# Starting one octet's token work a step sooner, and reordering TensorE at the end of an octet, in a fused vision-tower kernel

## The diff under test

The second half of `embed` ends at step 5 in place of 6, the adding of positions moves from steps 5 and 6 to steps 4 and 5, z is made at step 6 in place of 7, and ACT takes up z at step 7 in place of step 0 of the next octet. The rest of the chain moves one step with it. At an octet's end PE now spreads the next octet's step 3 and makes its C before the last `add_states`; before, both stood at the head of the next octet, behind it. The mean-square product now precedes the surplus product in step 1, the surplus goes to bank 7 in place of bank 6, and B is copied before the square in place of after it. The 14 warm-up matmuls ahead of the loop are left out.

```diff
                         if after:
                             pe.wait_ge(s_bcact, x)
+                            if not (isinstance(x, int) and x < 2):
+                                pe.wait_ge(s_cu, x - 1)
...
                 if part == 3:
                     pe.wait_ge(s_sq, x + 1)
-                    if not (isinstance(x, int) and x == 0):
-                        pe.wait_ge(s_cu, x)
...
             def surplus(o, next_states):
                 pe.wait_ge(s_cbr, o + 1)
                 if next_states:
-                    pe.wait_ge(s_sp, o * 6 + 10)
-                nc.tensor.matmul(bank(6, 128, W), minus_eighth[:, :], cb_rows[:, :], start=True,
+                    pe.wait_ge(s_bcact, o + 2)
+                nc.tensor.matmul(bank(7, 128, W), minus_eighth[:, :], cb_rows[:, :], start=True,
                                  stop=True).then_inc(s_cbp, 1)
...
                 for m in range(STEPS):
-                    if m == 0:
-                        c_product(o, par)
-                    if m + AHEAD < STEPS or next_states:
+                    if m and (m + AHEAD < STEPS or next_states):
                         pe.wait_ge(s_v, o * STEPS + m + AHEAD)
                         if m + AHEAD == STEPS:
                             pe.wait_ge(s_u, o + 2)
                         spread_u((par + (m + AHEAD) // STEPS) % 2, (m + AHEAD) % STEPS)
+                    if next_states and m in PROJECT_A:
+                        project(o + 1, 1 - par, PROJECT_A[m])
                     if m == 1:
                         surplus(o, next_states)
-                    if next_states and m in PROJECT_A:
-                        project(o + 1, 1 - par, PROJECT_A[m])
                     if next_tokens and m in EMBED_A:
                         embed(o + 2, par, uses + 1, *EMBED_A[m])
                     if m:
                         add_states(o, par, m - 1)
-                    if next_states and m in PROJECT_B:
-                        project(o + 1, 1 - par, PROJECT_B[m])
                     if next_tokens and m in EMBED_B:
                         embed(o + 2, par, uses + 1, *EMBED_B[m])
-                    if next_tokens and m == STEPS - 1:
+                    if next_tokens and m == 6:
                         project(o + 2, par, 0)
+                if next_states:
+                    pe.wait_ge(s_v, (o + 1) * STEPS + AHEAD)
+                    spread_u(1 - par, AHEAD)
+                    c_product(o + 1, 1 - par)
                 add_states(o, par, STEPS - 1)
 
-            PROJECT_A, PROJECT_B = {1: 2, 2: 3}, {}
-            EMBED_A, EMBED_B = {4: (3, 5), 5: (7, 9), 6: (10, 12)}, {3: (0, 3), 4: (5, 7), 5: (9, 10)}
+            PROJECT_A = {0: 2, 1: 3}
+            EMBED_A, EMBED_B = {3: (3, 5), 4: (5, 7), 5: (9, 12)}, {2: (0, 3), 4: (7, 9)}
...
-            warm(14)
             pe.wait_ge(s_u, 1)
             pe.wait_ge(s_bias, 1)
-            for m in range(AHEAD):
+            for m in range(AHEAD + 1):
                 if m:
                     pe.wait_ge(s_v, m)
                 spread_u(0, m)
+            c_product(0, 0)
...
                 if part == 1:
                     act.wait_ge(s_sp, x * 6 + 5)
                     fn(dl[:, :, :], ze[:, :, :], ACT.Ln, s_sp, bias=1.0)
+                    act.wait_ge(s_bc, x + 1)
+                    fn(b_rows[:, par, 0:W], psum[:, 7, 0:W], ACT.Copy, s_bcact, scale=0.25)
                 if part == 2:
                     act.wait_ge(s_spv, x + 1)
                     fn(ze[:, :, :], dl[:, :, :], ACT.Square, s_sq)
-                    act.wait_ge(s_bc, x + 1)
-                    fn(b_rows[:, par, 0:W], psum[:, 7, 0:W], ACT.Copy, s_bcact, scale=0.25)
-                if part == 2:
                     act.wait_ge(s_ms, x + 1)
...
-            def octet(o, par, next_states, splits={}):
+            def octet(o, par, next_states, next_tokens, splits={}):
                 for m in range(STEPS):
-                    if next_states:
-                        for part in PREPARE_AT.get(m, ()):
-                            prepare(o + 1, 1 - par, part)
+                    if next_states and m in PREPARE_AT:
+                        prepare(o + 1, 1 - par, PREPARE_AT[m])
+                    if next_tokens and m == 7:
+                        prepare(o + 2, par, 0)
...
-            PREPARE_AT = {0: (0,), 1: (1,), 2: (2,), 3: (4,)}
+            PREPARE_AT = {0: 1, 1: 2, 2: 4}
...
             for m in range(5):
                 decay(0, 0, m)
+            prepare(1, 1, 0)
...
-                V.tensor_tensor(cu[:, :, :], psum[:, 6, 0:W].unsqueeze(1).to_broadcast([128, 2, W]),
+                V.tensor_tensor(cu[:, :, :], psum[:, 7, 0:W].unsqueeze(1).to_broadcast([128, 2, W]),
                                 u[:, par, 1:].rearrange("p (k w) -> p k w", w=W), ALU.mult).then_inc(s_cu, 1)
...
-            STATES_AT = {1: (1,), 2: (6, 4)}
-
-            TOKENS_AT = {5: 0, 6: 1}
+            STATES_AT = {0: (1,), 2: (6, 4)}
+
+            TOKENS_AT = {4: 0, 5: 1}
```

More of the change, by code:

```diff
@@ L683, in _ @@
                 decay(0, 0, m)
+            prepare(1, 1, 0)
             with act.Fori(0, LOOPED // 2) as o2:
                 for par in range(2):
-                    octet(o2 * 2 + par, par, True)
-            octet(OCTS - 2, 0, True, {5: 0})
-            octet(OCTS - 1, 1, False, {2: 1})
+                    octet(o2 * 2 + par, par, True, True)
+            octet(OCTS - 2, 0, True, False, {5: 0})
+            octet(OCTS - 1, 1, False, False, {2: 1})
             def stage_batch(j):
```

## The program it belongs to

```python
h = patches @ W + b + pos_emb                          # tokens, per image 36 x 192
bc = x @ W_bc;  B_sel, C_sel = bc[..., :n], bc[..., n:]
delta = softplus(x @ W_dt @ W_dtp + b_dt)
delta = delta * rsqrt(mean(delta * delta, axis=-1) + 1e-06) * rms_scale
delta = soft_clamp(delta, 0.0001, 10.0)                # center + half * tanh(...)
half = 0.5 * delta[..., None] * A
A_bar = (1 + half) / (1 - half)
B_bar = sqrt(delta[..., None]) * B_sel[:, :, None, :] / (1 - half)
Bx = B_bar * (0.5 * (x + x_prev))[..., None]
_, all_h = associative_scan(op, (A_bar, Bx), axis=1)
y = sum(C_sel[:, :, None, :] * all_h, axis=-1) + D_param * x
h = layernorm(h + y)
h = layernorm(h + ffn(h))                              # routed experts and shared expert
```

## Where the time went without the edit

| | before |
|---|---|
| time, median of 3 runs | 663.92 us (657.53 to 664.04) |
| profiled execution: time, span | 664.34 us, 662.5 us |
| mean granted PE clock | 0.786 |
| busy: PE, DVE, ACT, POOL | 566.0, 497.7, 291.9, 185.2 us |
| chain that ended last: PE, issue, DVE, ACT, DMA | 63%, 12%, 11%, 5%, 5% |

### One profiled run, no edit

One profiled execution on the slowest core, in us unless ns is written; L12 is line 12 of the kernel. 1 busy time (PEld: TensorE's weight loads), 2 busy tenths in 40 slices (PEclk: granted clock), 3 DMA queues, 4 the chain that ended last, 5 costly groups with the idle time before them and its releaser, 6 DMA issues.

```text
span 662.5 us, 8626 instructions
## 1 busy us (share of the span) xinstructions
PE 566.0 (85%) x2611; PEld 357.4 (54%) x2611; DVE 497.7 (75%) x930; ACT 291.9 (44%) x535; POOL 185.2 (28%) x183
## 2 busy tenths in 40 slices
PE   7887989979898899897756926697999999999995
PEld 5442433433333333333211303366999999999994
DVE  2337877997967978679998984748777777878773
ACT  0545563575445435644667204232433343334341
POOL 0023342442523424424447644110111111111010
PEclk9595765785858857668985555597999999999998
DMA  6056190380730911704809221000000000000000
GB/s 209 27 125 165 33 255 1 78 212 2 179 107 14 238 36 49 184 0 100 224 14 220 91 90 42 0 1 1 6 12 6 11 6 6 12 6 12 6 13 12
DMA packets 17736, 46.47 MB, mean 70 GB/s; under 512 B 2833, under 2 KB 7025, under 8 KB 17719
## 3 DMA queue, kind: packets, MB, share of 16 engines
q1 hardware_dynamic: 16791, 45.94, 26.2%
q10 hardware_dynamic: 928, 0.33, 0.2%
HBM read 42.67 MB, written 3.59 MB: 70 GB/s over the span
## 4 chain that ended last, share of the span: by engine, by line
PE 63%; issue 12%; DVE 11%; ACT 5%; DMA 5%; POOL 2%; SPq 2%; DVEq 0%; POOLq 0%; ACTq 0%
PE psum L533 21%; PE psum L561 6%; PE psum L356 5%; PE psum L324 5%; PE psum L388 5%; DVE ch L960 3%; PE psum L544 2%; DMA abar<-lnd_rows 2%; PE psum L336 2%; PE psum L335 2%; DVE v L932 2%; DVE h L950 2%; PE psum L347 1%; ACT L593 1%; PE psum L348 1%
## 5 line engine op out<-in xcount | busy, mean ns | idle before, releaser
L766 POOL TENSOR_TENSOR vsum<-v 128x888 f32<-128x888 f32 x64 | 109.9, 1718 | 195.3 <-DVE h L950 189.8
L950 DVE TENSOR_TENSOR_SCAN h<-abar,vsum 128x888 f32<-128x888 f32 x64 | 135.9, 2123 | 3.7
L593 ACT ACTIVATE abar<-abar,decay_bias 128x288 f32<-128x288 f32 x192 | 88.1, 525 | 69.2 <-DMA abar<-lnd_rows 69.2
L356 PE MATMUL psum<-u,spread 32*128 32x296 f32 x384 | 67.2, 607 | 41.9 <-DVE v L932 39.6
L932 DVE TENSOR_TENSOR v<-psum,b_rows 128x888 f32<-128x888 f32 x64 | 68.1, 1063 | 43.7 <-PE psum L356 42.1
L388 PE MATMUL psum<-ch,gather 128*32 128x296 f32 x384 | 62.9, 579 | 17.3 <-DVE ch L960 17.1
L356 PEld LDWEIGHTS psum<-u,spread 32*128 32x128 f32 x384 | 25.6, 240 | 83.9 <-DVE v L932 63.4
L593 ACT ACTIVATE h<-psum 128x576 f32<-128x576 f32 x54 | 35.2, 651 | 77.8 <-PE psum L533 77.8
L960 DVE TENSOR_TENSOR ch<-h,psum 128x888 f32<-128x888 f32 x64 | 68.4, 1068 | 0.1
L324 PE MATMUL psum<-patch_sb,w_tok_sb 128*128 128x296 f32 x192 | 66.9, 485 | 1.1 <-DMA patch_sb<-in_patches_dram 1.1
L1147 DVE TENSOR_TENSOR prod<-psum,h 128x576 f32<-128x576 f32 x54 | 40.9, 758 | 19.9 <-ACT h L593 19.9
(11 more groups left out here) (188 smaller groups left out, 889.6 us busy)
## 6 DMA issues: line engine op xcount, KB each, us to landing
abar<-lnd_rows SPq DMA_DIRECT2D x64, 444.0 KB, 8.2
patch_sb<-in_patches_dram SPq DMA_DIRECT2D x7, 888.0 KB, 10.9
lnd_rows<-lnd SPq DMA_DIRECT2D x48, 37.0 KB
raw_low<-in_w_low_dram SPq DMA_DIRECT2D x3, 576.0 KB
raw_tail<-in_w_tail_dram SPq DMA_DIRECT2D x3, 576.0 KB
out_dram<-ot SPq DMA_DIRECT2D x18, 96.0 KB, 1.6
raw_rest<-in_w_rest_dram SPq DMA_DIRECT2D x3, 297.0 KB
patch_sb<-in_patches_dram SPq DMA_DIRECT2D x2, 444.0 KB, 5.5
```

What stands on the lines that cost most here:

```text
L356: mm = nc.tensor.matmul(bank(i, 128, W), spread[rows, q, :], u[rows, par, k * W:(k + 1) * W], start=True, stop=True, tile_position=(r * 32 ...
L593: i = nc.scalar.activation(out, in_, f, **kw)
L766: nc.gpsimd.tensor_tensor(vsum[:, m % 2], v[:, m % 2, 0:3 * W], v[:, m % 2, 1:3 * W + 1], ALU.add).then_inc(s_vs, 1)
L950: V.tensor_tensor_scan(f3(h[:, :, :]), f3(abar[:, m % AB]), vsum[:, m % 2], 0.0, ALU.mult, ALU.add).then_inc(s_h, 1)
```

## Forecast, written ahead of the run

Neither DVE nor PE was taken as full: their hand-overs bound an octet of about 45 us. Minus 4, minus 2, plus 2.4, plus 2.7 gave about minus 0.9 us per octet, minus 5 over six: 659 us, range 645 to 672.

## Measured

Run time went up by 0.76%.

The kernel after takes 667.79 us (median of 14 runs, 666.45 to 669.41) beside 664.22 us of the kernel before (14 runs, 657.53 to 672.44) on the same chip. The ratio is 1.0076 with a 95% interval of 1.0049 to 1.0104: slower by 0.8%, where 659 us had been forecast.

The account below looks back on a forecast made before the run.

Parts of the forecast that it names:

- That the last two octets stay unchanged: Two last octets and expert stage: left unchanged, so the forecast's saving was counted over six octets only.
- That z, begun one step sooner, saves about 4 us at an octet's end: Octet's end: with z during step 6, DVE's 5.06 us wait for the spread falls to near 1 us.
- That the wait for rs, the root mean square, goes, 2 us: Later in the octet: with dl made one step earlier, most of DVE's 2.12 us wait for rs goes.
- What the head would cost, 2.4 us for dl and 2.7 us for the rest: Octet's head: DVE waits 2.4 us for dl; correction some 2.5 us more, next spread about 1 us, summed as 2.7.
- The sum of minus 0.9 us per octet: Per octet: minus 4, minus 2, plus 2.4, plus 2.7 us; over six octets minus 5 us.
- The strongest way to the other side: PE blocked at the mean-square product keeps the low clock all octet: octet 47.4 us, kernel 677 us; no separate chance.

Follow-up runs that it names:

- the second pair: Both kernels run once more, unchanged, for a second trace of each: before 661.59 us in one execution; after 668.20 us, ratio to before 1.0139.

## Review

### Why the prediction was wrong

The prediction said 659 us, a gain of 5 us; the kernel became slower, 667.8 beside 664.2 us (ratio 1.0076, 1.0049 to 1.0104). The main cause: in an octet's head (its first steps, from DVE's product cb_rows to lnd, the logarithm near the end of the next octet's chain) the change leaves the three Tanh of a decay on ACT between the Ln that makes dl, the softplus, and the square of dl. That adds two table loads per octet (48 of 1.283 us in the kernel, 34 before) and holds the square back. PE, which follows its own order, stood idle 2.65 us for it and held the mean-square product, the surplus product, the state sum and the next spread behind it, so that DVE waited. With that decay alone moved behind the chain's second Exp, the kernel took 646.2 us (ratio to before 0.9829, 0.9755 to 0.9904).

- **That the last two octets stay unchanged: the step that failed.** The sum had nothing for them. The seventh octet makes no z (the product with which a later octet's chain begins) and so has nothing to gain at its end, but it has the new head, which starts the last octet's chain. In both traces of after this head took 21.7 us, in the two of before 14.9 us at the full clock and 18.5 us at half of it: 3.2 us are lost by order at the same clock, up to 6.8 us with the clock. With the old order restored in that octet alone the head took 16.8 us (at a clock of 0.78) and the kernel 664.2 us. From lnd to ACT's last copy of a result every trace of every kernel took 58.5 us, so each microsecond lost there arrives at the end.
- **That z, begun one step sooner, saves about 4 us at an octet's end: the right mechanism, too large.** DVE's wait there is gone in every octet. But the 5.06 us from which the 4 us were worked out belong to one octet in which z ran at the low clock; where it ran at the high clock, DVE had waited only 0.76 to 0.85 us. The mean over octets two to six was 3.2 and 3.3 us in the two traces of before. With the new end and the old order of the head, octets two to six took 41.0 us, before 44.7 and 44.3 us, and that kernel took 643.95 us (ratio to before 0.9787).
- **That the wait for rs, the root mean square, goes, 2 us: right.** DVE had waited 2.5 and 2.2 us per octet for it in the two traces and waits no more.
- **What the head would cost, 2.4 us for dl and 2.7 us for the rest: right in its places and nearly in its size.** The wait for dl was 2.0 and 2.1 us on average (1.4 to 2.5). The correction, which had not waited, waited 2.9 us (2.5 named). The spread in the head, for which DVE had waited 1.5 and 1.2 us, took 1.9 us, 0.4 to 0.7 more (1 named). The two were named with 3.5 us and entered the sum as 2.7; they measured 3.3 to 3.6.
- **The sum of minus 0.9 us per octet.** With these terms as measured it is minus 0.4 us in the first pair of traces and plus 0.2 us in the second. The octets agree: minus 0.6 and 0.0 us. Over all six looped octets 4.0 us were gained in the first pair, which the seventh head alone turned into a loss; in the second pair 5.7 us were lost, 5.5 of them in the first octet (49.3 us, before 43.8). Most of the cost was not of the move itself: with one decay moved on ACT 21.6 us came back.
- **The strongest way to the other side** was PE held at the mean-square product at the low clock, an octet of 47.4 us and 677 us in all. The wait was there (2.65 us), but the clock was not low throughout: octets two to six ran at 0.73 to 0.77 and took 43.7 to 44.7 us.
- **Two side causes.** The surplus product behind the mean-square product cost little by itself: with the two exchanged the kernel took 663.3 us, 4.5 us less, and where the wait of 2.9 us for the correction went, that for the spread grew from 1.9 to 3.9 us. The missing warm-up products are not what lost: the kernels of 643.95 and 646.2 us lack them too.

The table load, 1.283 us on average over the 48 of the kernel, agrees in its duration with the Trainium skill, "ScalarE: Activation LUTs", section "What ACT_TABLE_LOAD costs", which gives about 1283 ns. That section of the Trainium skill adds a drain of about 1380 ns to each switch; the trace shows none here (the Copy before the load ended at 101.15 us, the load began at 101.17 and lasted 1.28 us, and the Tanh began at 102.46), so the measurement decides.

Open: about 1 us behind the octets (the norm and the experts took 265.1 us in both traces of after, 263.8 and 264.6 before), for which no run here gives a reason; and why DVE waits 7 us for dl in the first octet's head of after (1.7 and 0.7 us before), though the second octet begins at 98.7 and 99.4 us there and began at 101.8 and 96.9 before.

### What to carry to other kernels

When a chain is moved one step sooner, list for every engine what its fixed order now puts between the chain's links: a single decay between Ln and square cost all that the move had won, and moving it made the whole change worth 1.7% against the kernel before. Read a wait from several rounds before it enters a sum: the 5.06 us taken here was 0.8 us in other octets of the same trace. Count heads and ends apart: in the last round of a pipeline the cost of the new order stays on the path while its gain may have nothing to act on.

### What was not expected of the hardware

The octets of one kernel are unlike each other, and PE's granted clock goes with it: in the first trace of before, octets two to six took 42.65, 46.87, 45.27, 46.87 and 41.91 us at mean granted clocks of 0.74, 0.65, 0.73, 0.65 and 0.84, and DVE's wait behind z at their ends was 0.85, 5.06, 4.13, 5.07 and 0.76 us. In after, where z is no longer on the path at an octet's end, they took 43.69 to 44.70 us at 0.73 to 0.77; the waits for the correction and the spread were the same in each head (2.92 and 1.93 us), and only that for dl varied (1.46 to 2.54 us). The time of before scattered from 657.5 to 672.4 us, that of after from 666.5 to 669.4 us. That z's clock is the reason for the wider scatter is an inference; no run tested it.
